# A graph layer on one core: edges ten steps ahead of the atoms, the whole table zeroed first, no direct pairs

### What is the reference?

```python
xa = ssp(x)
g = edge_attr_64 @ W_k2f
xi = ssp(xa @ W_i + b_i)
xj_feat = ssp(xa @ W_j + b_j)
pxj = g * xj_feat[dst]
xj = segment_sum(pxj, src, num_segments=n_atoms)
m = xi + xj
for l in range(3):
    y = ssp(m)
    m = m + (ssp(y @ W_res1[l] + b_res1[l]) @ W_res2[l] + b_res2[l])
m = ssp(m)
out = layernorm(x + u * x + (m @ W_out + b_out))
```

### What was edited?

Edges begin at step 0 and atoms at step 10 (`FIRST`), so 60 steps are run: ten of edges alone, 39 of both, and the rest of atoms alone (with the last edges' later parts). The whole table is zeroed, by 49 stores of 1 MB: six before the steps and three in each of the next steps. The gathers' targets are loaded in the layout in which they are used, without a transpose, in two parts (8 groups first); gathers run 28 groups ahead. `attr` and `srow` have four buffers. Every pair's `xi` goes to its own tensor and is added on GpSimd. Most constants are set by VectorE instead of GpSimd.

```diff
-    AHEAD = 32
+    AHEAD = 28
+    RING = 4
-    DIRECT = 10
+    FIRST = 10
+    SPAN = FIRST + PAIRS + 1
+    FILL_NOW = 6
+    FILL_STEP = 3
+    EARLY = 8
-    CCHUNKS = -(-(DUMP + EG - DIRECT * PAIR) // (128 * CROWS))
+    CCHUNKS = -(-(DUMP + EG) // (128 * CROWS))
...
-            for g in range(EGROUPS + 2):
-                step(g, g < EGROUPS, 1 <= g <= EGROUPS, g >= 2)
+            for g in range(SPAN):
+                step(g, g < EGROUPS, 1 <= g <= EGROUPS, 2 <= g < EGROUPS + 2)
+
+        def atoms(g):
+
+            a = g - FIRST
+            return a, 0 <= a < PAIRS, a == PAIRS
...
-                sp.wait_ge(s_aT, g - 1)
+                sp.wait_ge(s_aT, g - RING + 1)
                 load_attr(g)
-                sp.wait_ge(s_same, g - 1)
+                sp.wait_ge(s_same, g - RING + 1)
                 load_srow(g)
...
+            sp.dma_start(dst_i[:, 0:EARLY, :], dst[0:EARLY * EG]
+                         .rearrange("(g p j) -> p g j", p=128, j=ET)).then_inc(s_dst[0], 16)
+            sp.dma_start(dst_i[:, EARLY:EGROUPS - 1, :], dst[EARLY * EG:full]
+                         .rearrange("(g p j) -> p g j", p=128, j=ET)).then_inc(s_dst[1], 16)
...
-            load_xj(0, 0)
-            load_xj(0, 1)
+            for q in range(2):
+                load_xj(0, q)
+                load_xi(0, q)
...
                 if c == 0:
                     pool.wait_ge(s_filled, 16 * CCHUNKS)
-                    for k in range(4):
-                        pool.wait_ge(s_sp[k], 16 * DIRECT // 2)
...
             for q in range(2):
                 add_bias(0, q)
-
-            def pair(i, direct=False, last=False):
-                if not last and not direct:
+            for q in range(2):
+                add_sums(0, q)
+
+            def pair(i, last=False):
+                if not last:
                     for q in range(2):
                         add_sums(i + 1, q)
...
+            for c in range(FILL_NOW):
+                fill_table(c)
...
                 for u in range(UNITS):
-                    step1 = (front or u < 2 and mid) and not (g == 0 and u < 2)
-                    if UNITS * g + u < CCHUNKS:
-                        fill_table(UNITS * g + u)
+                    step1 = (first or u < 2 and after) and not (a == 0 and u < 2)
+                    if u < FILL_STEP and FILL_NOW + FILL_STEP * g + u < CCHUNKS:
+                        fill_table(FILL_NOW + FILL_STEP * g + u)
```

More of the change, by code:

```diff
@@ L67, in gnn_kernel @@
     HELD = 16
-    AHEAD = 32
+    AHEAD = 28
     COPIES = 16
+    RING = 4
     DUMP = N + 1
-    DIRECT = 10
+    FIRST = 10
[3 more added lines that the diff above has]
+    EARLY = 8
     LEAD = 3
-    ROWS_AT = 20
+    ROWS_AT = 30
     CROWS = 16
-    CCHUNKS = -(-(DUMP + EG - DIRECT * PAIR) // (128 * CROWS))
-    ACC_ROWS = DIRECT * PAIR + 128 * CROWS * CCHUNKS
-    assert DIRECT % 2 == 0
+    CCHUNKS = -(-(DUMP + EG) // (128 * CROWS))
+    ACC_ROWS = 128 * CROWS * CCHUNKS
     acc = nc.dram_tensor("message_sums", (ACC_ROWS, F), fp32, kind="Internal").ap()
-    xi_dram = nc.dram_tensor("atom_layer_results", ((PAIRS - DIRECT) * PAIR, F), fp32, kind="Internal").ap()
-    acc_chunks = acc[DIRECT * PAIR:ACC_ROWS, :].rearrange("(p r) f -> p (r f)", p=128)
+    xi_dram = nc.dram_tensor("atom_layer_results", (PAIRS * PAIR, F), fp32, kind="Internal").ap()
+    acc_chunks = acc.rearrange("(p r) f -> p (r f)", p=128)
     src_rows = nc.dram_tensor("source_rows", (EGROUPS, COPIES, EG), fp32, kind="Internal").ap()
@@ L123, in gnn_kernel @@
         row_rest = start_rows[:, 2 * NRES * F:4 * NRES * F].rearrange("p (l f) -> p l f", f=F)
-        irow = sb("irow", [64, 2, EG], i32)
-        irow_f = sb("irow_f", [64, 2, ET, 128])
-        dst_i = sb("dst_i", [128, ET, 64], i32)
+        irow = sb("irow", [64, EG], i32)
+        irow_f = sb("irow_f", [128, 2 * EG])
+        rows_f = irow_f[0:EGROUPS, 0:EG].rearrange("g (j p) -> g j p", j=ET)
+        dst_i = sb("dst_i", [128, 64, ET], i32)
         src_f = sb("src_f", [128, ET, 64])
@@ L132, in gnn_kernel @@
         xe_own = sb("xe_own", [128, 8, ET * F])
-        attr = sb("attr", [128, 2, ET * K])
-        srow = sb("srow", [128, 2, EG])
+        attr = sb("attr", [128, RING, ET * K])
+        srow_own = sb("srow_own", [128, 2, EG])
+        srow = [srow_own[:, i, :] for i in range(2)] + [irow_f[:, i * EG:(i + 1) * EG] for i in range(2)]
         ee = sb("ee", [128, 2, EG])
@@ L180, in gnn_kernel @@
         s_idx = sem("indices_loaded")
+        s_dst = [sem("first_targets_loaded"), sem("targets_loaded")]
         s_pad = sem("padding_set")
         s_const = sem("constants_made")
+        s_dconst = sem("constants_by_vector")
+        s_wk = sem("edge_weight_zeros")
         s_iT = sem("indices_transposed")
@@ L198, in gnn_kernel @@
         s_ga = [sem(f"gathered_{i}") for i in range(GATHERED)]
-        s_la = [sem("edge_loads_even"), sem("edge_loads_odd")]
+        s_la = [sem(f"edge_loads_{i}") for i in range(RING)]
         s_pass = sem("pool_passed")
@@ L286, in load_attr @@
                 n = 128 if g < EGROUPS - 1 else TAILP
-                sp.dma_start(attr[0:n, g % 2, :], edge_attr[g * EG:g * EG + n * ET, :]
-                             .rearrange("(p j) c -> p (j c)", j=ET)).then_inc(s_la[g % 2], 16)
+                sp.dma_start(attr[0:n, g % RING, :], edge_attr[g * EG:g * EG + n * ET, :]
+                             .rearrange("(p j) c -> p (j c)", j=ET)).then_inc(s_la[g % RING], 16)
             def load_srow(g):
-                sp.dma_start(srow[:, g % 2, :], src_rows[g, :, :].unsqueeze(1)
-                             .to_broadcast((COPIES, 128 // COPIES, EG))).then_inc(s_la[g % 2], 16)
+                sp.dma_start(srow[g % RING], src_rows[g, :, :].unsqueeze(1)
+                             .to_broadcast((COPIES, 128 // COPIES, EG))).then_inc(s_la[g % RING], 16)
             def first_x(g, q):
@@ L301, in load_x @@
                              .rearrange("(p j) f -> p j f", j=TILES)).then_inc(s_x[q], 16)
[L303 to L313, removed]
             def load_xj(base, q):
@@ L320, in load_xi @@
             def load_xi(i, q):
-                sp.dma_start(xi_nat[:, q, :, :], xi_dram[bass.ds((i - DIRECT) * PAIR + q * GROUP, GROUP), :]
+                sp.dma_start(xi_nat[:, q, :, :], xi_dram[bass.ds(i * PAIR + q * GROUP, GROUP), :]
                              .rearrange("(p j) f -> p j f", j=TILES)).then_inc(s_xi[q], 16)
@@ L326, in store_xi @@
                 sp.wait_ge(s_PU, UNITS * i + 2 * q + 2)
-                rows_of = acc if i < DIRECT else xi_dram
-                lo = (i if i < DIRECT else i - DIRECT) * PAIR + q * GROUP
-                sp.dma_start(rows_of[lo:lo + GROUP, :].rearrange("(p j) f -> p j f", j=TILES),
+                lo = i * PAIR + q * GROUP
+                sp.dma_start(xi_dram[lo:lo + GROUP, :].rearrange("(p j) f -> p j f", j=TILES),
                              z[:, 2 * (i % 2) + q, :, :]).then_inc(s_sp[2 * (i % 2) + q], 16)
             def next_x(g, q):
-                sp.wait_ge(s_X, UNITS * (g - 2) + 2 * q + 2)
+                if g >= 2:
+                    sp.wait_ge(s_X, UNITS * (g - 2) + 2 * q + 2)
                 first_x(g, q)
             def next_edges(g):
-                sp.wait_ge(s_aT, g - 1)
+                sp.wait_ge(s_aT, g - RING + 1)
                 load_attr(g)
-                sp.wait_ge(s_same, g - 1)
+                sp.wait_ge(s_same, g - RING + 1)
                 load_srow(g)
+            sp.wait_ge(s_pad, 1)
+            sp.dma_start(irow[0:EGROUPS - 1, :], src[0:full].rearrange("(g e) -> g e", e=EG)).then_inc(s_idx, 16)
+            sp.dma_start(irow[EGROUPS - 1:EGROUPS, 0:TAIL],
+                         src[full:E].rearrange("(o e) -> o e", o=1)).then_inc(s_idx, 16)
+            sp.dma_start(dst_i[:, 0:EARLY, :], dst[0:EARLY * EG]
+                         .rearrange("(g p j) -> p g j", p=128, j=ET)).then_inc(s_dst[0], 16)
+            sp.dma_start(dst_i[:, EARLY:EGROUPS - 1, :], dst[EARLY * EG:full]
+                         .rearrange("(g p j) -> p g j", p=128, j=ET)).then_inc(s_dst[1], 16)
+            sp.dma_start(dst_i[0:TAILP, EGROUPS - 1, :], dst[full:E]
+                         .rearrange("(p j) -> p j", j=ET)).then_inc(s_dst[1], 16)
+            for g in range(RING):
+                load_attr(g)
             sp.wait_ge(s_cdve, 1)
-            sp.dma_start(src_rows, irow_f[0:EGROUPS, 1, :, :].rearrange("g j p -> g (j p)").unsqueeze(1)
+            sp.dma_start(src_rows, irow_f[0:EGROUPS, 0:EG].unsqueeze(1)
                          .to_broadcast((EGROUPS, COPIES, EG))).then_inc(s_scr, 16)
@@ L349, in _ @@
             load_srow(1)
-            for g in range(1, EGROUPS):
-                for q in range(2):
[L353 to L359, removed]
+            sp.wait_ge(s_iT, 1)
+            load_srow(2)
+            load_srow(3)
+            for g in range(2, SPAN):
+                a = g - FIRST
+                if a == -2:
```

(154 more changed lines are left out.)

### What did one profiled run look like?

The page is one execution under the profiler, slowest core; times in us unless marked ns, Lnnn a source line. Parts: engine busy times, 40 slices in busy tenths (PEclk is TensorE's granted clock), DMA queues, the critical chain, the costliest instruction groups (busy, mean ns, idle before and its releaser), DMA issues.

```text
span 2272.7 us, 39275 instructions
## 1 busy us (share of the span) xinstructions
PE 2036.8 (90%) x9631; PEld 1273.0 (56%) x9793; DVE 1714.7 (75%) x4309; ACT 1975.4 (87%) x3726; POOL 1712.7 (75%) x1863
## 2 busy tenths in 40 slices
PE   2776999999960599999999999999999999999996
PEld 2676998999950244444444444444444444444443
DVE  2565998999950288888888888888888888888885
ACT  2565998999940599999999999999999999999995
POOL 7762777777756466667888888888888888888886
PEclk8888999999985799999999999999999999999998
DMA  8999998999953223233333334333333333333331
GB/s 283 409 407 355 260 270 231 261 261 261 263 130 27 48 102 111 102 111 148 128 122 138 138 138 148 148 148 129 124 134 139 138 148 148 148 134 123 131 138 65
DMA packets 140328, 388.91 MB, mean 171 GB/s; under 512 B 18619, under 2 KB 52135, under 8 KB 135127
## 3 DMA queue, kind: packets, MB, share of 16 engines
q1 hardware_dynamic: 97079, 319.28, 38.7%
q0 software_dynamic: 34496, 25.72, 7.9%
q10 hardware_dynamic: 8672, 42.93, 4.7%
HBM read 228.70 MB, written 159.15 MB: 171 GB/s over the span
## 4 chain that ended last, share of the span: by engine, by line
ACT 29%; PE 25%; issue 11%; DVE 2%; POOL 1%; ACTq 0%; DMA 0%; POOLq 0%; DVEq 0%; SPq 0%
ACT e L674 20%; PE ps L1174 12%; ACT t L685 9%; PE ps L1183 8%; PE ps L1150 4%; DVE uf L924 2%; PE ps L1162 1%; POOL message_sums L472 0%; ACTq L672 0%; POOL z L526 0%; DMA message_sums<-comb,rows 0%; POOL rstd L515 0%; DMA xj_nat<-message_sums 0%; DVE z L944 0%; DVE stats L953 0%
## 5 line engine op out<-in xcount | busy, mean ns | idle before, releaser
L1174 PE MATMUL ps<-ug,w 128*128 128x512 f32 x2352 | 1162.8, 610 | 8.4 <-issue 1.2
L924 DVE SCALAR_TENSOR_TENSOR ug<-t,ps 128x512 f32<-128x512 f32 x1176 | 762.9, 683 | 297.0 <-ACT t L685 286.0
L674 ACT ACTIVATE e<-ps 128x512 f32<-128x512 f32 x1372 | 790.9, 635 | 120.5 <-PE ps L1150 111.1
L1174 PEld LDWEIGHTS ps<-ug,w 128*128 128x128 f32 x2352 | 403.5, 189 | 527.4 <-DVE ug L924 374.3
L685 ACT ACTIVATE t<-e 128x512 f32<-128x512 f32 x784 | 515.6, 665 | 3.1
L685 ACT ACTIVATE t<-e,expb 128x512 f32<-128x512 f32 x588 | 452.9, 770 | 1.6
L472 POOL DMA_INDIRECT message_sums<-comb,rows x196 | 313.5, 1600 | 139.9 <-issue 132.0
L526 POOL TENSOR_SCALAR z<-z,rstd,shift 128x128 f32<-128x128 f32 x784 | 340.1, 458 | 20.8 <-POOL shift L521 20.8
L505 POOL TENSOR_TENSOR xj_nat<-xj_nat,xi_nat 128x1024 f32<-128x1024 f32 x78 | 184.7, 2368 | 157.8 <-DMA xi_nat<-atom_layer_results 157.8
L489 POOL TENSOR_TENSOR x_ring<-x_ring,u 128x1024 f32<-128x1024 f32 x98 | 230.7, 2380 | 96.5 <-DMA x_ring<-in_x_dram 96.4
L496 POOL TENSOR_TENSOR x_ring<-x_ring,brow 128x1024 f32<-128x1024 f32 x98 | 231.5, 2397 | 0.0
(11 more groups left out here) (118 smaller groups left out, 2477.7 us busy)
## 6 DMA issues: line engine op xcount, KB each, us to landing
x_ring<-in_x_dram SPq DMA_DIRECT2D x196, 512.0 KB, 5.4
xj_nat<-message_sums SPq DMA_DIRECT2D x98, 512.0 KB, 3.6
out_dram<-z SPq DMA_DIRECT2D x98, 512.0 KB, 2.6
message_sums<-start_rows ACTq DMA_DIRECT2D x40, 1024.0 KB, 12.4
atom_layer_results<-z SPq DMA_DIRECT2D x78, 512.0 KB, 3.8
xi_nat<-atom_layer_results SPq DMA_DIRECT2D x78, 512.0 KB, 4.5
srow<-source_rows SPq DMA_DIRECT2D x49, 256.0 KB
message_sums<-z SPq DMA_DIRECT2D x20, 512.0 KB, 21.3
```

The costliest lines, as they stand in the source:

```text
L674: nc.scalar.activation(e[:, q, h * HALF:(h + 1) * HALF], ps[:, bank(s, q) + h, :], ACT.Exp, **kw).then_inc(s_exp, 1)
L924: nc.vector.scalar_tensor_tensor(out=target[:, q, half], in0=t[:, q, half], scalar=CAP, in1=ps[:, lo + h, :], op0=ALU.min, op1=ALU.max).th ...
L1174: nc.tensor.matmul(ps[:, lo + h, :], w, ug[:, q, h * HALF:(h + 1) * HALF], start=bool(s % 2) and h == 0, stop=True, skip_group_check=True) ...
```

### How fast was the old version?

| | before |
|---|---|
| median of 3 runs | 2274.73 us (2269.04 to 2282.31) |
| the profiled execution, its span | 2274.76 us, 2272.7 us |
| mean granted clock | 0.957 |
| busy: PE, ACT, DVE, POOL | 90%, 87%, 75%, 75% |
| zeroing stores `message_sums<-start_rows` | 40 x 1024 KB, 12.4 us to landing |
| addition of `xi` on POOL (L505) | 78 x 2368 ns |
| multiplication by u on POOL (L489) | 98 x 2380 ns |
| addition of the bias on POOL (L496) | 98 x 2397 ns |
| TensorE's waits for `srow` at the transposes of `attr` (L1060), up to 640 us | 64.6 us |

### What was expected?

GpSimd's scatter-add stream was taken as the bound: started near 200 us and lasting 528 us, it ends 34 us sooner, less 6 us given back; 28 to 35 us off in sum, predicted 2242 us, range 2208 to 2266.

### Faster or slower?

Slower: a run takes 1.8% more time than it did.

The kernel after takes 2315.31 us (median of 4 runs, 2313.69 to 2317.86) against 2273.26 us before, a ratio of 1.0183 (95% interval 1.0161 to 1.0205): slower by 42 us. The profiled execution has a span of 2313.6 us, before 2272.7 us. Two things told above have to be mended: the edges come sorted by `dst`, not by `src`, and the table takes 50 zeroing stores, not 49.

The account below looks back on a forecast made before the run.

Parts of the forecast that it names:

- Gathers don't bind.: First stage, GpSimd: 112 gathers at 1.25 us, from about 12 us on, end near 155 us and set no limit.
- The atoms end near 670 us.: First stage: from 200 us, 35 steps of both at about 10.9 us and ten of atoms alone at about 8.5 us.
- The scatters start when the table is filled, near 200 us.: First stage: about 77 MB moved at 407 GB/s until the fill ends, so scatter-adds start at about 200 us with the start.
- The other way that was named: Loads of edge rows queue behind the fill, scatters start at 240 us, kernel about 2290 us; slower was given 0.06.
- Then 528 us for the stream.: GpSimd's scatter-adds: 42 groups with gathers at 11.0 us, 7 without at 9.5 us; ends near 728 us, 34 us sooner.
- The stream's start sets the end.: End of first stage: the change does not quicken the scatter-add stream, it can only start it earlier than 223.5 us.
- 6 us given back at the hand-over: Start of stage two: first sums wait 12 us for GpSimd's passes and an addition, where the landings took 6.5 us.
- The pairs that are no longer direct: Stage two: these ten pairs add nothing, since TensorE is 99% busy in either kind.

### Why was the prediction wrong?

The forecast was a gain of 33 us (2242 us, range 2208 to 2266); the kernel became 42 us slower.

**The main cause is the supply of gathered rows.** The change lets the edges run ten steps ahead, but cuts the gathers' lead (the groups of edges whose rows are gathered before the first scatter-add) from 32 groups to 28 and leaves their rate alone: GpSimd issues two gathers, half a group of edges, beside each group of scatter-adds, one in 11 us. The edges need a whole group in each 11 us step. The lead ran out at about 503 us; from there a step took 21 us, for eight steps TensorE waited before the transposes of gathered rows (66.0 us of the 77.4 us of such waits in the kernel; the rest is the first group's), and the atoms, behind the edges in every engine's fixed order, ended at 786 us. With the lead put back to 32 alone the kernel took 2285.6 us against 2315.3 us and the waits fell to 13.8 us; with a lead of 26 it took 2352.7 us and they rose to 105.1 us; with the lead left at 28 and three gathers instead of two beside each group it took 2293.2 us and they fell to 10.6 us. So 30 of the 42 us are this.

With the gathers in time the forecast would still have been missed: 2285.6 us is 44 us above 2242. With that lead the stream of scatter-adds began at 217 us where the forecast had 200, and stage two's first load of sums, which follows the last landing, went out at 765 us where it had 728: the stream lasted 548 us and not 528.

Point by point:

- *"Gathers don't bind."* This step failed, and it is why the kernel became slower. Only the first 112 gathers were counted, which end near 155 us; the other 84 go out two at a time behind the scatters, the last at 671.4 us. The rows for it stood in the profile of before: its last gather was issued at 596.4 us, and its edges, at 230 us five steps further back than those of the changed kernel (step 11 against 16), needed their last rows only at 643 us.
- *The atoms end near 670 us.* They ended at 786 us, for the same reason. Even when fed they end later than that: 708 us with the lead of 32. Some 12 of these 38 us are the ten steps of atoms alone, which take 9.7 us each and not the 8.5 us that was estimated, for which the forecast named no row.
- *The scatters start when the table is filled, near 200 us.* They started at 213.6 us, after GpSimd had waited 59.3 us for the fill (the zeroing of the table). The right thing was named as the limit, but the time was short by 14 us: TensorE waited 43.2 us for the first edges' source numbers, so that the ten steps without atoms lasted until 132 us, and ScalarE issues the fill three stores to a step, the last at 204.5 us. In the kernel before, the fill was not alone in setting the start: its last store was issued at 208.2 us, and GpSimd was at its gathers until 219.5 us, held up 44.0 us by buffers that were not yet free, and waited 3.9 us more.
- *The other way that was named: loads of edge rows queue behind the fill, and the scatters start at 240 us.* The scatters started sooner than before, not later. Whether the wait of 43.2 us for the source numbers came of the fill or of the store and load that make them, no run shows.
- *Then 528 us for the stream.* It took 540 us from first to last issue alone. The 42 groups with gathers took 11.2 us each, near the forecast of 11.0. The 9.5 us for the last seven, without gathers, fit a stretch in which nothing else runs (9.7 us each in the kernel before, 665 to 742 us); beside working engines they took 10.9 us in the kernel after (from 682.7 to 748.2 us), nearly as long as with gathers. The rate is also not GpSimd's issues alone, as the forecast had it: each group is made to wait until the last scatter-add before it has landed.
- *The stream's start sets the end.* Right as a mechanism, hidden here by the atoms: with the lead of 32 and a table of half the size the first scatter went out at 174.9 us instead of 217.2 us, and the kernel took 2240.5 us instead of 2285.6 us.
- *6 us given back at the hand-over*, between the last scatter-add and the first sums of stage two. It was 8 us with the lead of 32 (from the last scatter's issue to the end of the kernel 1522.4 us, before 1514.1 us). In the kernel as changed it is the atoms that hand over: from their last result at 786 us, a store of 2.9 us, a load of 7.2 us and GpSimd's last pass and additions follow.
- *The pairs that are no longer direct (whose `xi` was stored straight into the table of sums) add nothing in stage two.* Right to within 3 us: from its first sums to the end stage two lasts 1507 us before and 1511 us after. But direct pairs also spare filling; with four instead of ten the kernel before took 2295.2 us, its first scatter 18 us later. In the changed kernel, with ten steps without atoms, the first scatter went out 10 us sooner than before all the same.

What remains of the loss with the lead of 32 is 12 us between the spans of the two traces: the last scatter 3 us later, for a stream that starts 6 us sooner but lasts 10 us longer, and 8 us at the hand-over. That split is read from the two traces; no run took the hand-over apart.

### What carries over to other kernels?

When one consumer is moved ahead, look at what feeds it to the very end: a lead is a stock, and where the supply is half the use, each group of lead not taken costs the time of two half-group refills at the end, as long as the shortage sets the end (here about 19 us for a group: 2352.7 us with a lead of 26 groups, 2315.3 us with 28). And look for where the stock is free: GpSimd waited 59 us for the fill before its first scatter, while a gather costs it 1.25 us; the sixteen more gathers of a lead of 32 moved that first scatter by 3.6 us. When two streams must both end before the next stage, work out the end of each.

### What did the hardware show that was not expected?

Two gathers between groups of scatters cost the stream next to nothing. A group's four issues take 1.57 us each; the next group is made to wait for the last one to land, and in the trace of the changed kernel the gathers fit into that wait:
```profile
529.64 1.56 POOL L480 DMA_INDIRECT message_sums<-comb,rows  x1 [0.30 <-issue]
531.51 1.02 POOL L465 DMA_INDIRECT ug<-in_x_dram,dst_i  x1 [0.30 <-issue]
532.84 0.98 POOL L465 DMA_INDIRECT ug<-in_x_dram,dst_i  x1 [0.30 <-issue]
534.51 1.62 POOL L480 DMA_INDIRECT message_sums<-comb,rows  x1 [0.69 <-issue]
```
The last scatter-add of the kernel before landed 3.39 us after its issue began; 1.57 us of that are the issue. With the lead of 32 the groups with two gathers took 11.4 us on the mean, those without 11.2 us while the other engines still worked; in the kernel before, with the other engines idle, groups without gathers took 9.7 us (665 to 742 us). A third gather no longer fits whole: with a lead of 28 and three gathers beside each of the first 28 groups, these took 12.0 us each, and the stream 553.8 us where it took 544.6 us with a lead of 32 and two gathers, the edges being fed in both. The Trainium skill, "DMA: Bandwidth & Descriptors", section "Anatomy of one DMA — SWDGE (gpsimd) path", puts most of a DMA's fixed cost of about 2 us into the receipt of the write, heaviest for HBM. The trace agrees in so far as 1.8 of the 3.39 us come behind the issue; what fills them it does not show.

While the table is filled from ScalarE's queue, loads on SyncE's queue land later as well: those of atom rows (`x_ring`, 512 KB each) in 18.9 us (median of those up to 260 us), over the whole kernel in 5.5 us; between 114 and 170 us the DMA share was 1.02, at 413 GB/s. The Trainium skill, "Trainium Kernel Development and Optimization", section "Key Constraints", says that the queues of SyncE, ScalarE and GpSimd run on the same 16 DMA engines. The later landings agree with that.
